# Two-layer graph network on one core: h of groups 2 to 7 transposed by DMA, first loads in pieces, last transposes and products of a row placed later

### What does this kernel compute?

```python
def _L0_gnn_ref(x, adj, weight, bias, node_w, edge_w):
    node_att = softmax(x @ node_w, axis=0)
    h = x @ edge_w
    e = where(adj > 0, h @ h.T, -9e15)
    edge_att = softmax(e, axis=1)
    support = x @ weight
    return adj * (node_att * edge_att) @ support + bias

h = maximum(layernorm(x), 0.0)
x = x + _L0_gnn_ref(h, adj, L0_weight, L0_bias, L0_node_w, L0_edge_w)
h = maximum(layernorm(x), 0.0)
x = x + relu((adj @ h) @ L1_weight)
```

### What was edited?

The first group of x is loaded as four tiles and the edge weight as four pieces, each with its own semaphore, and they are used piece by piece; group 0 has four banks for its transposes. From group 2 on, ScalarE and VectorE make the two f16 halves of h itself in `shared` (`h_hl`), and four DMA transposes per group write `hT`; groups 0 and 1 stay on TensorE. The loops over groups are unrolled. In the rows, the transposes of the last score chunk, the copy of its result and its store stand later, and `make_y` stands one chunk later.

```diff
-            sp.dma_start(xg[:, 0], x_groups[0]).then_inc(xg_in[0], 16)
-            sp.dma_start(stage_edge..., edge_w...).then_inc(edge_in, 16)
+            for t in range(GT):
+                sp.dma_start(xg[:, 0, t], x_tiles[t]).then_inc(x0_in[t], 16)
+            for k in range(KD):
+                sp.dma_start(stage_edge[:, k * D:(k + 1) * D], edge_w[k * P:(k + 1) * P, :]).then_inc(edge_in[k], 16)
...
+            def transpose_hg(g, slot):
+                for t in range(GT):
+                    sp.wait_ge(h_lo_made, (g - SPLIT_FROM) * GT + t + 1)
+                    if t == 0:
+                        sp.wait_ge(s_done, (g - 1) * GT)
+                    if t == 0 and slot == 2:
+                        sp.wait_ge(logits_made, (GROUPS - 1) * GT)
+                    sp.dma_start_transpose(hT[slot][:, :, :, t * P:(t + 1) * P].rearrange("p h k n -> p (h k) n"),
+                                           h_hl[:, t].rearrange("p h n -> p (h n)")).then_inc(hT_in[g % 2], 16)
+            for g in range(SPLIT_FROM, GROUPS):
+                load_xg(g)
+                if g >= SPLIT_FROM + 2:
+                    transpose_hg(g - 2, g % 2)
...
+            transpose_hg(GROUPS - 2, 0)
             sp.wait_ge(h_made, TILES)
             load_adj(0)
             load_adj(1)
             load_x(0)
-            sp.wait_ge(hT_done, GROUPS * KD)
+            transpose_hg(GROUPS - 1, 2)
...
-                    if c == 2 and first_moved(i) < CHUNKS:
+                    if c == (4 if i else 2) and first_moved(i) < CHUNKS:
                         store_scoresT(i, CHUNKS - 1)
... ScalarE
+            def h_hi_of(g, t):
+                act.wait_ge(h_made, g * GT + GT)
+                if t == 0 and g > SPLIT_FROM:
+                    act.wait_ge(hT_in[(g - 1) % 2], (g - SPLIT_FROM + 1) // 2 * GT * 16)
+                nc.scalar.activation(h_hl[:, t, 0], hg[g % 2][:, t], ACT.Relu).then_inc(h_hi_made, 1)
...
                     if ahead is not None and not first:
-                        hT_hi(g + 1, m, ahead)
+                        h_hi_of(g + 1, m)
...
                 p_hi_of(i, 2)
-                if first_moved(i) < CHUNKS:
+                if i == 0:
                     copy_scoresT(i, CHUNKS - 1)
...
                 p_hi_of(i, 4)
+                if i and first_moved(i) < CHUNKS:
+                    copy_scoresT(i, CHUNKS - 1)
... VectorE
+            def h_lo_of(g, t):
+                dve.wait_ge(h_hi_made, (g - SPLIT_FROM) * GT + t + 1)
+                nc.vector.scalar_tensor_tensor(out=h_hl[:, t, 1], in0=hg[g % 2][:, t], scalar=0.0, in1=h_hl[:, t, 0],
+                                               op0=ALU.max, op1=ALU.subtract).then_inc(h_lo_made, 1)
...
-            dve.wait_ge(xg_in[0], 16)
-            gather_stats(0, 0)
+            for t in range(GT):
+                dve.wait_ge(x0_in[t], 16)
+                nc.vector.bn_stats(stats[:, t, :], xg[:, 0, t]).then_inc(stats_made, 1)
             dve.wait_ge(stats_made, GT)
             gather_variances(0)
+            edge_lo(0)
             normalise(0, 0)
             for k in range(KD):
                 hT_lo(0, k, 0)
+                if k + 1 < KD:
+                    edge_lo(k + 1)
... TensorE
+            def first_halves(k):
+                pe.wait_ge(hT_lo_made, k + 1)
+                pe.wait_ge(w_lo_made, k + 1)
...
-                    if ahead is not None and not first:
-                        transpose_h(g + 1, m, ahead)
-                    if m == 0:
+                    if m == 0 and 0 < g < SPLIT_FROM:
                         pe.wait_ge(hT_lo_made, g * KD + KD)
+                    if m == 0 and g >= SPLIT_FROM:
+                        pe.wait_ge(hT_in[g % 2], g // 2 * GT * 16)
                     wait_from(pe, g_lo_made, g * KD + m - 1)
                     product(g_ps[m % 2], lambda a, k: edge_hl[:, a, k, m * P:(m + 1) * P],
-                            lambda b, k: hT[slot][:, b, k, :], g_done)
+                            lambda b, k: hT[slot][:, b, k, :], g_done, first_halves if first and m == 0 else None)
...
                     add_products(i - 1, c)
-                    k = CHUNKS - 2 + c - (0, PASSED)[i == 1]
-                    if first_moved(i) <= k < CHUNKS:
-                        transpose_scores(i, k)
-                    if c == 1 and i >= 3:
+                    k = c - (0, PASSED)[i == 1]
+                    if k == 0 and first_moved(i) < CHUNKS - 1:
+                        transpose_scores(i, CHUNKS - 2)
+                    if k == 3 and first_moved(i) < CHUNKS:
+                        transpose_scores(i, CHUNKS - 1)
+                    if c == 2 and i >= 3:
                         make_y(i - 3)
```

More of the change, by code:

```diff
@@ L15 @@
 GT = 4
+SPLIT_FROM = 2
 GROUPS = TILES // GT
@@ L241, in build_program @@
               for a in (probs[:, 0:2048].bitcast(f16), probs[:, 2048:4096].bitcast(f16), arena[:, 3].bitcast(f16))]
+        h_hl = shared[:, 4096:8192].rearrange("p (t h n) -> p t h n", t=GT, h=2)
         xg = arena[:, 0:2].rearrange("p a n -> p (a n)").bitcast(f32).rearrange("p (s t d) -> p s t d", s=2, t=GT)
@@ L269, in build_program @@
         hT_ps = [banks[:, b, :] for b in (0, 1)]
+        hT0_ps = [banks[:, b, :] for b in (0, 1, 4, 5)]
         g_ps = [banks[:, b, :] for b in (2, 3)]
@@ L278, in build_program @@
         ones_made = sem("ones_made")
-        edge_in = sem("edge_in")
+        edge_in = [sem(f"edge_in{k}") for k in range(KD)]
+        x0_in = [sem(f"x0_in{t}") for t in range(GT)]
         weight_in = sem("weight_in")
@@ L293, in build_program @@
         hT_lo_made = sem("hT_lo_made")
+        h_hi_made = sem("h_hi_made")
+        h_lo_made = sem("h_lo_made")
+        hT_in = [sem("hT_in0"), sem("hT_in1")]
         g_done = sem("g_done")
@@ L364, in _ @@
         def _(sp):
-            sp.dma_start(xg[:, 0], x_groups[0]).then_inc(xg_in[0], 16)
-            sp.dma_start(stage_edge.rearrange("p (k n) -> p k n", k=KD),
-                         edge_w.rearrange("(k p) n -> p k n", p=P)).then_inc(edge_in, 16)
+            for t in range(GT):
+                sp.dma_start(xg[:, 0, t], x_tiles[t]).then_inc(x0_in[t], 16)
+            for k in range(KD):
+                sp.dma_start(stage_edge[:, k * D:(k + 1) * D], edge_w[k * P:(k + 1) * P, :]).then_inc(edge_in[k], 16)
             sp.dma_start(xg[:, 1], x_groups[1]).then_inc(xg_in[1], 16)
@@ L374, in _, with load_xg @@
             sp.dma_start(bias_sb[:, :], bias.rearrange("(o n) -> o n", o=1).to_broadcast((P, D))).then_inc(bias_in, 16)
[L376 to L381, removed]
+            def load_xg(g):
+                sp.wait_ge(h_made, (g - 1) * GT)
+                sp.dma_start(xg[:, g % 2], x_groups[g]).then_inc(xg_in[g % 2], 16)
+            def transpose_hg(g, slot):
[11 more added lines that the diff above has]
+                    transpose_hg(g - 2, g % 2)
             def load_adj(n):
@@ L603, in hi_of_weight @@
                 nc.scalar.activation(to, src, ACT.Copy, scale=W_SCALE).then_inc(w_hi_made, 1)
-            hi_of_weight(edge_hl[:, 0].rearrange("p k n -> p (k n)"), stage_edge, edge_in)
+            for k in range(KD):
+                hi_of_weight(edge_hl[:, 0, k], stage_edge[:, k * D:(k + 1) * D], edge_in[k])
             def hT_hi(g, k, slot):
                 act.wait_ge(hT_done, g * KD + k + 1)
-                if slot == 2 and k == 0:
-                    act.wait_ge(logits_made, (GROUPS - 1) * GT)
                 wait_from(act, s_done, (g - 1) * GT)
-                nc.scalar.activation(hT[slot][:, 0, k], hT_ps[k % 2], ACT.Relu).then_inc(hT_hi_made, 1)
+                nc.scalar.activation(hT[slot][:, 0, k], hT0_ps[k] if g == 0 else hT_ps[k % 2], ACT.Relu).then_inc(hT_hi_made, 1)
+            def h_hi_of(g, t):
[3 more added lines that the diff above has]
+                nc.scalar.activation(h_hl[:, t, 0], hg[g % 2][:, t], ACT.Relu).then_inc(h_hi_made, 1)
             def s_hi_of(j, t):
@@ L620, in project @@
             def project(g, ahead, supports=True):
-                first = isinstance(g, int) and g == 0
+                first = g == 0
                 for m in range(KD):
                     if ahead is not None and not first:
-                        hT_hi(g + 1, m, ahead)
+                        h_hi_of(g + 1, m)
                     act.wait_ge(g_done, g * KD + m + 1)
@@ L638, in _ @@
             hi_of_weight(w1_hl[:, 0].rearrange("p k n -> p (k n)"), stage_w1, w1_in)
-            with act.Fori(0, (GROUPS - 4) // 2) as s:
-                project(s * 2 + 1, 0)
-                project(s * 2 + 2, 1)
+            for g in range(1, GROUPS - 3):
+                project(g, 1 - g % 2)
             project(GROUPS - 3, 0)
@@ L880, in hT_lo @@
                 dve.wait_ge(hT_hi_made, g * KD + k + 1)
-                nc.vector.scalar_tensor_tensor(out=hT[slot][:, 1, k], in0=hT_ps[k % 2], scalar=0.0, in1=hT[slot][:, 0, k],
```

(71 more changed lines are left out.)

### Where does the old version spend its time?

The page is one execution under the profiler, slowest core; times in us unless marked ns, Lnnn a source line. Parts: engine busy times, 40 slices in busy tenths (PEclk is TensorE's granted clock), DMA queues, the critical chain, the costliest instruction groups (busy, mean ns, idle before and its releaser), DMA issues.

```text
span 1824.2 us, 23829 instructions
## 1 busy us (share of the span) xinstructions
PE 1784.8 (98%) x8618; PEld 854.4 (47%) x8618; DVE 985.2 (54%) x2103; ACT 720.2 (39%) x1130; POOL 68.2 (4%) x80
## 2 busy tenths in 40 slices
PE   6999989999999999999999999999999999999998
PEld 3444544444544554444444444444444444444444
DVE  7766366556666666766666767676752333331000
ACT  3322364444544455445645545453531322220000
POOL 0000000000000000000000000000000000000000
PEclk9999999999999999999999999999999999999999
DMA  5112177777878878998898998999989999999300
GB/s 181 41 44 75 57 182 181 201 186 191 196 186 201 213 189 198 225 223 214 192 228 202 224 239 192 237 220 255 220 193 249 300 317 310 308 304 254 89 17 23
DMA packets 570874, 353.76 MB, mean 194 GB/s; under 512 B 445328, under 2 KB 509584, under 8 KB 558480
## 3 DMA queue, kind: packets, MB, share of 16 engines
q1 hardware_dynamic: 570768, 352.40, 76.8%
HBM read 161.22 MB, written 82.05 MB: 133 GB/s over the span
## 4 chain that ended last, share of the span: by engine, by line
PE 82%; DMA 5%; DVE 4%; ACT 3%; issue 3%; SPq 2%; POOL 0%; DVEq 0%; ACTq 0%; POOLq 0%
PE banks L1280 28%; PE banks L1197 27%; PE banks L1328 24%; PE banks L1203 3%; DMA probs<-scores_scratch 1%; ACT probs L659 1%; SPq L424 1%; DVE shared L834 1%; DMA arena<-shared 1%; DMA scores_scratch<-scoresT_sb 1%; DVE probs L998 1%; ACT shared L699 1%; DMA arena<-scoresT_sb 1%; DMA x_sb<-in_x 0%; DVE stats L854 0%
## 5 line engine op out<-in xcount | busy, mean ns | idle before, releaser
L1280 PE MATMUL banks<-s_hi,arena 128*128 128x512 f16 x2048 | 625.2, 380 | 0.0
L1280 PE MATMUL banks<-s_lo,arena 128*128 128x512 f16 x1024 | 389.2, 380 | 0.0
L1280 PEld LDWEIGHTS banks<-s_hi,arena 128*128 128x128 f16 x2048 | 201.0, 98 | 237.8 <-issue 2.9
L1197 PE MATMUL banks<-gT_lo,gT_hi 128*128 128x512 f16 (+1 forms) x576 | 209.7, 366 | 0.0
L1197 PE MATMUL banks<-gT_hi,gT_lo 128*128 128x512 f16 (+1 forms) x576 | 209.7, 366 | 0.0
L1197 PE MATMUL banks<-gT_hi 128*128 128x512 f16 (+1 forms) x576 | 209.4, 366 | 0.2 <-DVE chunk_max L998 0.2
L834 DVE SCALAR_TENSOR_TENSOR shared<-probs,shared 128x512 f16<-128x512 f32 x236 | 163.1, 696 | 83.8 <-ACT shared L699 83.7
L699 ACT ACTIVATE shared<-probs 128x512 f16<-128x512 f32 x236 | 147.9, 628 | 134.4 <-DMA arena<-shared 117.9
L1007 DVE TENSOR_TENSOR probs<-probs,arena 128x512 f32<-128x512 f32 x256 | 175.5, 686 | 42.4 <-ACT probs L659 42.0
L1328 PE MATMUL banks<-gT_hi,arena 128*128 128x512 f16 x512 | 194.0, 379 | 0.0
L1328 PE MATMUL banks<-gT_lo,arena 128*128 128x512 f16 x512 | 194.0, 379 | 0.0
(11 more groups left out here) (98 smaller groups left out, 1701.1 us busy)
## 6 DMA issues: line engine op xcount, KB each, us to landing
arena<-in_adj SPq DMA_DIRECT2D x64, 1024.0 KB, 6.3
s_lo<-in_adj SPq DMA_DIRECT2D x32, 1024.0 KB, 9.7
scores_scratch<-scoresT_sb SPq DMA_DIRECT2D x112, 256.0 KB, 2.7
probs<-scores_scratch SPq DMA_DIRECT2D x112, 256.0 KB, 3.7
adj_scratch<-shared SPq DMA_DIRECT2D x64, 256.0 KB, 5.6
adj_scratch<-shared SPq DMA_DIRECT2D x32, 512.0 KB, 5.6
arena<-in_x SPq DMA_DIRECT2D x8, 1024.0 KB, 5.3
x_sb<-in_x SPq DMA_DIRECT2D x32, 256.0 KB, 3.6
```

The source lines that it names most:

```text
L1197: last = nc.tensor.matmul(bank, stationary(a, k), moving(b, k), start=(k == 0 and n == 0), stop=(k == KD - 1 and n == 2))
L1280: last = nc.tensor.matmul(att_ps[i % 2], pT[:, c, h, b, :], s[:, j, :], start=(j == 0 and m == 0), stop=(j == TILES - 1 and m == 2))
```

### What were the times without the change?

| what | value |
|---|---|
| time, median of 3 runs | 1823.85 us (1821.39 to 1826.04) |
| the profiled execution's own time | 1825.88 us |
| its span | 1824.2 us, 23829 instructions |
| TensorE (PE) busy | 1784.8 us, 98% |
| VectorE (DVE) busy | 985.2 us, 54% |
| ScalarE (ACT) busy | 720.2 us, 39% |
| DMA queue q1, share of 16 engines | 76.8% |
| x's first group, edge weight: read by an engine for the first time at | 6.60 us, 9.19 us |
| one f16 transpose by DMA of 128 x 1024 (h1T), issue to landing, min/median/max | 3.1/3.2/5.0 us |
| granted clock of the execution | 0.996 |

### What was expected?

TensorE was taken to set the end up to about 200 us. Gains of 11 + 3 + 11 + 2.5, about 27.5 us, less 1.5 us for new waits, left 26 us: 1798 us, between 1790 and 1808 us.

### Faster or slower?

Run time went down by 1.3%.

The changed kernel takes 1800.16 us, median of four runs (1797.18 to 1801.88), against 1823.82 us before (1821.39 to 1826.04). The ratio is 0.9871, 95% interval 0.9855 to 0.9887: about 23.5 us faster. The profiled execution took 1797.18 us, its span is 1795.4 us. In a later comparison the same kernel took 1798.06 us (median of five runs) against 1823.41 us (eleven runs), 25.4 us less.

What follows compares the result with a forecast made beforehand.

Steps and rivals of the forecast that it cites:

- Transposes of h: Groups 2 to 7: moving 24 fp32 blocks of 0.44 to 0.49 us off TensorE to DMA gives about 11 us.
- The rival forecast: DMA transposes land after the next group's products want them: 6 us in six groups, 36 us, about 1834 us; slower 0.03.
- The start: Loading in pieces lets TensorE gain 4 us of its 13.7 us wait; VectorE's nearly full queue leaves some 3 us.
- Row turns: Attention rows: waits of 12.9 us for raw scores and 4.5 us for h1's transfer; later places take 11 of 17 us.
- the handover from row 0 to row 1: In the attention rows, the wait at this handover was to stay despite the later places.
- The step that failed is y's: Attention rows: 4.5 us of waits for h1's transfer, mostly shorter than the move of one or two 2.6 us chunks.
- The clock: Around 265 us, a wait is followed by a lower granted clock; without the wait, some 2 to 3 us more gained.
- new waits: In the rows, ScalarE copies the last transposed scores later in its own queue; 1.5 us taken off the gain.

### Why the prediction held, and where it missed

The kernel was predicted at 1798 us, between 1790 and 1808 us, and measured at 1800.16 us, and at 1798.06 us in a second comparison. The main cause of the gain is that TensorE, which sets the end of the phase of the groups, no longer makes the 96 fp32 transposes of h: with these alone put back on TensorE (and the loops over the groups with them), the kernel took 1810.13 us beside 1798.06 us, so they are worth 12.1 us of the 25.4 us gained in that comparison. With the old order in the rows they are worth 17.5 us: 1822.64 us with only the start changed, 1805.13 us with start and transposes changed.

The forecast had most of the causes right, and its time was within 2.2 us of both measurements. That closeness is in part luck: less went of the waits in the rows than forecast, the transposes and the clock gave a little more, and the parts turned out to depend on each other, which a plain sum does not contain.

- **Transposes of h, 11 us forecast.** 24 blocks of 0.44 to 0.49 us between products of 2.59 us. Measured were 12.1 us, of which the traces show 10.9 us at the last g of group 7 (188.46 against 177.52 us). In groups 2 to 4 a group went from 22.93 to 20.84 us, 2.09 us less: four blocks of 0.44 us and a wait of 0.28 us for s_lo, which stood four times in the kernel before, in the groups that its loop covers. The forecast priced the blocks rightly and left out the small wait; whether this wait went with the transposes or with the loop is open. The first of the six sets of blocks gave only 0.9 us; without them TensorE waited twice for VectorE in group 1, 0.33 and 0.34 us. The rival forecast, transposes that land too late and cost 36 us, did not come true: the transfers had about 7 us to spare, and TensorE never waited for one. The Trainium skill, page "VectorE: DVE Perf Modes", section "The three transpose paths", puts a 128x128 bf16 transpose by TensorE at 390 ns and one by DMA at 1309 ns. The same page's section "Rules for kernel authors" advises TensorE where PSUM will do. In this trace too the DMA is the slower path, 3.0 us to landing for the two f16 halves of what TensorE transposed in one block of 0.44 us; yet the kernel gained, as TensorE was hardly ever idle in the groups (1.1 us in 160 us before) and the DMA's time was hidden.
- **The start, 3 us forecast.** TensorE was to gain 4 us and VectorE's full queue to leave 3. With the start alone changed, the kernel was 2.9 us faster by medians (0.7 to 5.8 us by the interval of the ratio); in its trace the lead was 4.4 us behind group 0 and 3.0 us from group 1 to group 7. VectorE was busy for 19.41 of the 20 us from 15 to 35 us, against 16.44 us before, and TensorE waited 0.78 us for it. The size held in the trace of the groups, and the rows fit the reason.
- **Row turns, 11 us of waits forecast.** Of the 17.4 us of waits for raw scores and for h1's transfer 8.7 us went and not 11. Waits for raw scores fell from 12.9 to 2.4 us; what is left is the handover from row 0 to row 1, as forecast. The step that failed is y's: its waits for h1's transfer were to shrink with the products one chunk later; they were 4.5 us before and 6.3 us after, and with y alone put back the kernel took 1798.91 us, no slower. From row tile 26 to 29 the updates of x at the end of a row tile come every 28.7 to 29.3 us before and every 28.6 to 29.7 us after, while TensorE's own work there is 8 chunks of products, one of scores and y's, ten times 2.6 us, and at most 17 transposes of 0.11 us. The chain of waits from 1243 to 1303 us of the changed kernel, by line, has no TensorE among its larger parts:

```profile
by line: DMA probs<-scores_scratch 18.2%; issue 15.4%; SPq L448 13.7%; ACT probs L687 9.4%; DVE probs L1049 8.0%; DVE shared L864 6.5%; DVE probs L1040 5.0%; SPq L454 4.7%; DVE scoresT_sb L864 4.5%; SPq L430 4.2%; DVE shared L1010 2.3%; ACT
```

It runs through the load of mirrored scores, the DMA queue, the exponential and VectorE's passes. So this chain, and not TensorE, sets the pace there, and a later place in TensorE's order takes nothing from such a wait. That is read from the chain and from the run with y alone put back; no run made the chain itself shorter.
- **The clock, 2 to 3 us forecast.** Before, the wait of 3.65 us in row 1 was followed by about 6 us at half clock, (0.50 + 0.50 + 0.42) x 2 = 2.8 us lost, and the changed kernel has 1.00 there. The term was right for row 1. Over the whole kernel the falls cost 6.8 us of the traced execution before and 1.7 us of the changed one, but those are single executions: worked out from span and mean granted clock of every execution, the mean loss is 6.3 us before (23 executions) and 3.2 us after (9), so the clock gave some 3 us. With row 1's transposes, copy and store alone put back the kernel took 1805.61 us, as much as with all places put back (1805.13 us), so nearly all that the new places give on top of the DMA transposes comes from row 1's. At the end of row tile 0 its wait of 3.3 us and 1.7 us of clock make the trace 5.1 us later.
- **The sum of the row turns.** Forecast were 11 + 2.5 - 1.5 = 12 us; the 1.5 us were for new waits behind ScalarE's later copy, and no row of TensorE's waits shows one. The table takes each trace from the last g of group 7 to VectorE's update of x for row tile 31. It has what the lower clock lost there, 2 us x (1 - granted clock) over the stretches of 2 us, and TensorE's idle time, which is the length less its busy time.

| kernel | length, us | lost by the clock | rest | TensorE idle | rest less idle |
|---|---|---|---|---|---|
| before | 1181.0 | 6.8 | 1174.3 | 17.7 | 1156.6 |
| start alone changed | 1183.9 | 8.6 | 1175.3 | 19.0 | 1156.3 |
| changed, all row places put back | 1174.8 | 3.4 | 1171.4 | 15.1 | 1156.3 |
| changed, row 1's places put back | 1175.9 | 3.4 | 1172.5 | 16.6 | 1155.9 |
| changed, y's place put back | 1168.9 | 3.3 | 1165.6 | 10.6 | 1155.0 |
| changed, h on TensorE | 1170.3 | 5.1 | 1165.2 | 9.8 | 1155.4 |
| changed, first trace | 1166.3 | 1.7 | 1164.6 | 8.9 | 1155.7 |
| changed, second trace | 1167.4 | 1.7 | 1165.7 | 10.2 | 1155.5 |

The last column is the same within 1.6 us, so what else differs between the eight traces in the rows is TensorE's idle time and the clock behind it. With the new places the idle time is 8.9 to 10.6 us, whether h goes by DMA or not and wherever y stands; with row 1 alone put back it is 16.6 us, and of the 7.7 us more than in the first trace of the changed kernel 3.3 us are the wait in row 1. The others are late waits in the rows, 2.03, 4.81 and 2.83 us against 2.63, 2.95 and 0.73 us, whose lengths differ between two traces of the changed kernel by up to 1.8 us; how much of them row 1's place made is open. From before to changed the traces show 7.5 to 8.8 us less idle time and 5.1 us less lost by the clock. By medians, putting the places back in the changed kernel costs 5 to 7 us, while start and rows without the DMA transposes gain 13.3 us, of which the start is 2.9 us, so 10.4 us for the rows. The parts do not add up, and the table shows where: with the old places the idle time is 19.0 us with h on TensorE and 15.1 us with h by DMA, and the clock takes 8.6 against 3.4 us. Why the waits are shorter there is open; no run tried it.

### What carries over to other kernels?

Work moved from the engine that sets the end to a slower path pays if the path has slack: compare when the last transfer lands with when its reader starts. Before a wait is shortened by a later place in the order, ask what sets the pace of the producer of what is waited for; if another chain does, the later place takes nothing from the wait. A wait of TensorE may cost half as much again by the clock behind it (3.3 us and 1.7 us here), and no fall of the clock followed a wait under 2.0 us in these traces, so look at the long waits first. And take two parts of a change apart in both orders: the transposes here are worth 12.1 us with the new places and 17.5 us with the old ones.

### What did the runs show of the hardware?

- Falls of the granted clock stood behind waits of TensorE. In the eight traces, past the start, all nine waits of 2.9 to 4.8 us were followed by one, and nine of the 21 waits of 2.0 to 2.8 us; the same wait of 2.42 us, at the handover from row 0 to row 1, was followed by a fall in four of the eight traces and in one of the two of the changed kernel. The clock then stood at 0.50 for some 3 to 7 us, at a price of 1.4 to 3.0 us. This agrees with the Trainium skill, page "TensorE: Matmul & The Clock Gate", section "Part 1: The HAM clock gate", by which the clock has two levels, 1.2 and 2.4 GHz: a stretch of 2 us that lies wholly in a fall reads 0.50 and one outside reads 1.00, and the values between, as 0.62, are of stretches that hold a part of each.
- These falls are a source of spread between executions. Of 23 runs of the kernel before, the five with a mean granted clock of 0.998 took 1821.35 to 1824.82 us, the four with 0.995 took 1824.61 to 1831.5 us.
- The granted clock read 1.00 for the first products of the kernel before, although TensorE went at half pace, with 5 matmuls in 2 us where 11 are usual:

```profile
20.00:22.00 2.00, 2.00 (x5) 1.00 0.36 131
22.00:24.00 2.00, 2.00 (x9) 1.00 0.00 0
24.00:26.00 2.00, 2.00 (x11) 1.00 0.00 0
```

In the changed kernel the 16 transposes of group 0 run without a gap ahead of the products, 3.58 us for the 16, half the pace of 0.44 us for four that they have in a steady group. In the first trace the first nine products then took 2.31 us, the full pace; in the second trace the first ones went at half pace, again with 1.00 in the clock column:

```profile
15.62:17.62 2.00, 2.00 (x7) 1.00 1.05 387
17.62:19.62 2.00, 2.00 (x11) 1.00 1.05 385
```

So the work ahead of the products was the same and their pace was not. At the start the count of matmuls tells more than the clock column.
